# z12 and v12 summed in place in PSUM, and ScalarE's copy of the bank with P6 moved ahead of both high parts of the turned x

### Which function is being tuned?

```python
output = jnp.einsum('bni,io->bno', x, weight)
q = jnp.einsum('bni,io->bno', x, wq)
k = jnp.einsum('bni,io->bno', x, wk)
alpha = jnp.einsum('bno,bmo->bnm', q, k)
alpha = jnp.maximum(alpha, 0.0) * (adj != 0)
alpha = jax.nn.softmax(alpha, axis=1)
x = _layernorm(x + jnp.einsum('bnm,bmo->bno', alpha, output))
```

### What does the change do?

z12 (the third sum of z) is no longer written to `parts[:, 5]` but over its own bank `product[2]`, and v12 over its own bank `attended[1]`; the high part (ScalarE) and the low part (VectorE) of each are then read from PSUM. In ScalarE's steps from the fourth on, `keep(g, 1, 6)` stands ahead of both `turn_part`s, where it stood between them.

```diff
+        def z_sum(i):
+            return (parts[:, 3], parts[:, 4], product[2][:])[i]
 # ScalarE
-                nc.scalar.copy(z_block(HIGH, J, n), two_rows(parts[:, 3 + i])).then_inc(z_high, 1)
+                nc.scalar.copy(z_block(HIGH, J, n), two_rows(z_sum(i))).then_inc(z_high, 1)
...
-                nc.scalar.copy(v_block(HIGH, n, j), two_rows(parts[:, place])).then_inc(v_block_high, 1)
+                nc.scalar.copy(v_block(HIGH, n, j), two_rows(place)).then_inc(v_block_high, 1)
...
                         keep(g, 0, 1)
-                        v_added_part(g - 1, 2, 5, 0, 1)
+                        v_added_part(g - 1, 2, attended[1][:], 0, 1)
                         blocks_part(g - 1)
+                        keep(g, 1, 6)
                         if not last:
                             turn_part(0)
-                        keep(g, 1, 6)
-                        if not last:
                             turn_part(1)
 # VectorE
-                nc.vector.tensor_tensor(parts[:, 3 + i], product[Z_BANK[k]][:], parts[:, kept],
-                                        ALU.add).then_inc(z_added, 1)
+                nc.vector.tensor_tensor(z_sum(i), product[Z_BANK[k]][:], parts[:, kept], ALU.add).then_inc(z_added, 1)
...
-                nc.vector.tensor_tensor(parts[:, place], v_bank(k)[:], parts[:, kept], ALU.add).then_inc(v_added, 1)
+                nc.vector.tensor_tensor(place, v_bank(k)[:], parts[:, kept], ALU.add).then_inc(v_added, 1)
...
-                nc.vector.tensor_tensor(v_block(LOW, 0, 1), two_rows(parts[:, 5]), v_block(HIGH, 0, 1).bitcast(F32),
+                nc.vector.tensor_tensor(v_block(LOW, 0, 1), two_rows(attended[1][:]), v_block(HIGH, 0, 1).bitcast(F32),
...
-                nc.vector.tensor_tensor(z_block(LOW, 0, 1), two_rows(parts[:, 5]), z_block(HIGH, 0, 1).bitcast(F32),
+                nc.vector.tensor_tensor(z_block(LOW, 0, 1), two_rows(z_sum(2)), z_block(HIGH, 0, 1).bitcast(F32),
...
-                add_up_v(g - 1, 5, 3, 1)
+                add_up_v(g - 1, attended[1][:], 3, 1)
```

More of the change, by code:

```diff
@@ L805, in step @@
                         act.wait_ge(out_ready, R * g)
-                        v_added_part(g, 0, 4, 1, 1)
+                        v_added_part(g, 0, parts[:, 4], 1, 1)
                         for r in (2, 3):
@@ L810, in step @@
                         t_part(g + 1, 3)
-                        v_added_part(g, 1, 3, 0, 0)
+                        v_added_part(g, 1, parts[:, 3], 0, 0)
                         return
@@ L1108, in rest @@
                 fold_and_mask(g - 1)
-                add_up_v(g - 1, 3, 2, 0)
+                add_up_v(g - 1, parts[:, 3], 2, 0)
                 subtract_max(g - 1)
-                add_up_v(g - 1, 5, 3, 1)
+                add_up_v(g - 1, attended[1][:], 3, 1)
                 softmax(g - 1, False)
@@ L1189, in step @@
                 dve.wait_ge(z_low_pool, 2 * (g - 1) + 2)
-                add_up_v(g, 4, 5, 2)
+                add_up_v(g, parts[:, 4], 5, 2)
             first_step()
```

### What does the profiler show before the change?

How to read it: one execution, slowest core, us unless ns; L and a number is a source line. 1 busy time by engine, 2 the same in 40 slices (tenths; PEclk the granted TensorE clock), 3 DMA queues, 4 the chain that set the end, 5 groups by cost and what they waited for, 6 DMA issues and landing times.

```text
span 472.0 us, 9279 instructions
## 1 busy us (share of the span) xinstructions
PE 454.2 (96%) x3343; PEld 429.3 (91%) x3343; DVE 400.5 (85%) x618; ACT 262.7 (56%) x443; POOL 345.4 (73%) x292
## 2 busy tenths in 40 slices
PE   6999999999999999999999999999999999999984
PEld 4788888898999999999999999999999999889974
DVE  4889898979888897979889797989989797985766
ACT  3645444665483756647284756638375664727342
POOL 1204969888869888888969878897988888896213
PEclk9999999999999999999999999999999999999998
DMA  8934332486181734518072542608173450502222
GB/s 199 251 107 83 97 74 39 91 246 211 30 235 27 180 102 90 186 31 239 11 183 95 140 138 62 207 9 221 57 178 100 90 185 3 178 1 93 86 90 90
DMA packets 72806, 55.88 MB, mean 118 GB/s; under 512 B 20560, under 2 KB 55376, under 8 KB 72784
## 3 DMA queue, kind: packets, MB, share of 16 engines
q1 hardware_dynamic: 72336, 55.20, 43.0%
q10 hardware_dynamic: 448, 0.39, 0.3%
HBM read 38.80 MB, written 16.78 MB: 118 GB/s over the span
## 4 chain that ended last, share of the span: by engine, by line
PE 72%; DVE 13%; POOL 6%; ACT 3%; issue 3%; DMA 1%; SPq 1%; POOLq 0%; DVEq 0%; ACTq 0%
PE product L362 41%; PE attended L362 12%; PE raw_logits L415 7%; PE attended L452 7%; PE raw_logits L417 3%; POOL xT L1251 2%; POOL t_raw L1298 2%; DVE linked L1007 2%; PE raw_logits L362 1%; DVE v L933 1%; DMA x_quads<-in_x 1%; DVE halfT L849 1%; ACT x_sb L680 1%; DVE blocks L1048 1%; DVE probs L1040 1%
## 5 line engine op out<-in xcount | busy, mean ns | idle before, releaser
L1251 POOL TENSOR_TENSOR xT<-halfT,xT 128x1024 fp32r<-128x1024 f32 x30 | 79.3, 2663 | 58.8 <-ACT xT L596 58.8
L1302 POOL TENSOR_TENSOR t_split<-t_raw,t_split 128x512 fp32r<-128x512 f32 x60 | 80.5, 1354 | 20.2 <-ACT t_split L654 20.2
L362 PE MATMUL product<-t_split,m_split 128*128 128x256 f32 x720 | 93.4, 284 | 1.0
L362 PEld LDWEIGHTS product<-t_split,m_split 128*128 128x128 f32 x720 | 89.8, 191 | 4.1 <-issue 2.6
L362 PE MATMUL product<-xT,m_split 128*128 128x256 f32 (+1 forms) x588 | 80.6, 291 | 0.3 <-DVE v L883 0.3
L362 PEld LDWEIGHTS product<-xT,m_split 128*128 128x128 f32 x588 | 76.8, 191 | 3.6 <-issue 0.4
L362 PE MATMUL product<-w_split,xT 128*128 128x256 f32 (+1 forms) x468 | 76.7, 314 | 2.8 <-DVE xT L861 1.5
L362 PEld LDWEIGHTS product<-w_split,xT 128*128 128x128 f32 x468 | 66.7, 191 | 8.7 <-DVE xT L861 1.9
L642 ACT CAST zT<-parts 128x512 fp32r<-128x512 f32 x45 | 28.0, 622 | 72.0 <-DVE parts L917 71.8
L415 PE MATMUL raw_logits<-xT,zT 128*128 128x256 f32 x256 | 61.0, 329 | 0.1
L680 ACT ACTIVATE x_sb<-x_sb,shift,rstd 128x512 f32<-128x512 f32 x63 | 48.1, 811 | 22.4 <-POOL shift L1269 22.4
(11 more groups left out here) (103 smaller groups left out, 836.0 us busy)
## 6 DMA issues: line engine op xcount, KB each, us to landing
x_sb<-in_x SPq DMA_DIRECT2D x16, 1024.0 KB, 5.3
x_quads<-in_x SPq DMA_DIRECT2D x60, 256.0 KB, 4.6
out<-x_sb SPq DMA_DIRECT2D x15, 1024.0 KB, 5.0
adj_sb<-in_adj SPq DMA_DIRECT2D x128, 16.0 KB, 1.8
t_raw<-in_L_gnn_wk SPq DMA_DIRECT2D x16, 64.0 KB, 3.7
x_sb<-in_L_gnn_wq SPq DMA_DIRECT2D x2, 512.0 KB, 4.8
out<-x_sb SPq DMA_DIRECT2D x4, 256.0 KB, 2.0
x_sb<-in_L_gnn_weight SPq DMA_DIRECT2D x6, 128.0 KB, 4.2
```

The costliest lines, as they stand in the source:

```text
L362: mm = nc.tensor.matmul(bank, stationary(c, s), moving(c, t), start=(starts and c == 0 and s == t), stop=(c == last and s == LOW), skip_gr ...
L1251: nc.gpsimd.tensor_tensor(xT[:, slot, h * H:(h + 1) * H, LOW, :], halfT[:, h], xT[:, slot, h * H:(h + 1) * H, HIGH, :].bitcast(F32), ALU.s ...
L1302: nc.gpsimd.tensor_tensor(t_split[:, i, :, LOW, :], t_raw[:, i], t_split[:, i, :, HIGH, :].bitcast(F32), ALU.subtract).then_inc(t_low, 1)
```

### How fast was the old version?

| what | value |
|---|---|
| time, median of 3 (lowest to highest) | 473.42 us (473.14 to 473.74) |
| the profiled execution: time, span | 473.96 us, 472.0 us |
| granted TensorE clock | 0.997 |
| busy: TensorE matmuls, weight loads | 454.2 us (96%), 429.3 us (91%) |
| busy: VectorE, GpSimd, ScalarE | 400.5 us (85%), 345.4 us (73%), 262.7 us (56%) |
| chain that ended last: TensorE, VectorE, GpSimd, ScalarE | 72%, 13%, 6%, 3% |
| z12's low part (line 943, VectorE), x15 | 693 ns least, 1798 median, 1833 most |
| v12's low part (line 933, VectorE), x13 | 681 ns least, 682 median, 2918 most |
| GpSimd's differences into `t_raw` (line 1298), four between 254.49 and 261.36 us | 1.30, 1.30, 1.29, 1.73 us |

### What happened to the run time?

The edit saved 1.4% of the run time.

The kernel with the change took 466.62 us (median of 4 runs, 465.81 to 466.89) against 473.28 us before (4 runs, 472.97 to 473.74): a ratio of 0.9856, 95% interval 0.9839 to 0.9873. That is 6.7 us faster; 1.5 us had been forecast.

The account below looks back on a forecast made before the run. From about 200 us a ring of the other engines, at 26.95 us a step, was taken to bound the kernel, not TensorE's 26.60. 473.4 + 1.5 (longer ring) - 3 (v12's two waits) = 471.9 us, range 467.9 to 474.7.

Parts of the forecast that it names:

- The ring: Middle steps: a loop through GpSimd, ScalarE and VectorE sets 26.95 us a step against TensorE's 26.60; 0.35 us lost at P7.
- The ring's new length: Same loop after the change: 0.58 us added by the moved copy, 0.43 us off for z12, so 0.15 us longer.
- The two long v12s: VectorE's low part of v12 near 112 and 410 us: 2.8 us instead of 0.68; reading PSUM counted as 3 us saved.
- rival of 475 us: Mask's comparison on VectorE still loses to `turn_low`, costing some 0.3 us a step; no chance of its own given.
- estimate of 0.43 us: z12's low part, no longer with two SBUF operands, spares GpSimd's fourth difference: 1.73 to 1.30 us, 0.43 off the ring.
- The looser ring: Other engines' loop looser than read, so all the waits go: 467 to 468 us; no chance of its own given.

### Why was the prediction wrong?

The main cause of the gain is that VectorE's low part of v12 and GpSimd's first low part of the turned x no longer hold each other up. Before, they started within 0.04 us of each other in each of the twelve steps looked at. In ten steps GpSimd paid: its part took 2.92 to 2.95 us instead of 2.40. In two VectorE paid: v12's low part took 2.92 us instead of 0.68. With v12 summed in place in PSUM and nothing else changed the kernel took 466.01 us against 473.28: the whole gain.

In the change as made this meeting has two cures, since the new order also parts the two by 0.6 us, and that order has a price of its own. With the order alone the meeting was gone too (the pair of low parts took 4.92 us instead of 5.36), yet the kernel took 471.82 us, because the moved copy lengthens the path of the other engines; with z12 in place as well it took 466.35 us. So under the new order most of the gain needs z12 in place too; the order with v12 in place and z12 in SBUF was not run. Of the 6.3 us that TensorE loses less in the twelve steps, 3.9 come from the two steps in which v12 was held up and 2.4 from the ten between.

*The ring.* The prediction read that a ring through GpSimd, ScalarE and VectorE, not TensorE, set the middle steps at 26.95 us, and that TensorE's wait at P7 was only where this showed. That held: with the copy of P6 moved ahead alone, P7 stopped waiting, the ring went to 27.08 us, TensorE waited in front of v's P3, and the kernel took 471.82 us.

*The ring's new length.* This step failed. The prediction added 0.58 us for the moved copy and took off 0.43 us for z12, and had a ring 0.15 us longer. Measured, it is 26.65 us, 0.30 us shorter. The missing term is v12: it was priced only in the two steps where VectorE paid, as a stall of TensorE; in the other ten GpSimd paid and the ring with it. With v12 alone in place the ring ran at its own 26.40 us until TensorE held it at 26.60. In the change the pair of low parts went from 5.36 to 4.92 us, and 26.95 + 0.58 - 0.43 - 0.44 = 26.66 us. Instead of 1.5 us more, TensorE lost 2.4 us less in these steps (2.69 before, 0.30 after). That is 3.9 of the 5.3 us by which the forecast of 471.9 us missed.

*The two long v12s.* The mechanism was right, the size too small: 3 us had been counted, and the two steps were 2.09 and 2.57 us too long, 4.66 us in all. Of this 3.9 us went, and 0.75 us stayed, because the mask's comparison was held up in the last of these steps. With z12 in place alone, where the ring is not late, the two steps were only 1.68 and 1.70 us too long, so part of the 4.66 us was not v12's stall by itself; which part was not traced.

*The mask.* The rival of 475 us had the mask's comparison start just behind the low parts of the turned x and be held up in every step. The danger was real: after the change it starts 0.01 us ahead of them. Once it started 0.03 us behind, took 2.54 us, and that step was 0.75 us too long. With both sums in place and the old order it is held up for about 2 us in each of the twelve steps and costs nothing.

*z12.* The estimate of 0.43 us held: GpSimd's fourth difference went from 1.73 to 1.29 us, and under the new order z12 in place took the ring from 27.08 to 26.67 us. Which part it plays depends on the others. In place alone it brought the middle steps to 26.60 us and the kernel to 468.88 us, with the two long v12s left. With v12 in place and the old order it changed nothing (465.83 us with it, 466.01 without), since either meeting gone is enough there; with the new order it is worth 5.5 us (466.35 us with it, 471.82 without).

*The order.* It brings nothing beside the sums in place. With both sums in place the old order took 465.83 us with no loss in the 12 steps, the change 466.62 us with 1.05 us lost; the runs of the two overlap (465.75 to 465.98 and 465.81 to 466.89).

*The looser ring.* The rival of 467 to 468 us, a ring looser than it was read, came nearest in time, but not for its reason: the ring was as tight as read, and a term that had been left out shortened it.

What stays open is why VectorE was held up just in the first and the last of the twelve steps. Both stand outside the loop that runs the ten between, in the kernel before and with z12 in place alone, but nothing was run to test that.

### What carries over to other kernels?

When two engines' instructions start within a few hundredths of a microsecond of each other and one of them is sometimes several times as long, look at both in the steps where the short time is usual: the other one is paying there. Price a meeting in every step, on whichever engine it falls, and ask if that engine stands in the ring that sets the step. A wait of TensorE shows where the lateness comes out, and moving work to cure that wait can make the ring longer.

### What did the runs show of the hardware?

In these traces a VectorE instruction that subtracts two SBUF operands and a GpSimd instruction that reads SBUF held each other up, and the one that was held up has the wait inside its own duration, so no view lists it as a wait: 2.95 us against 2.40 on GpSimd, 2.92 against 0.68 on VectorE. With v12 alone in place, so that one operand lies in PSUM, the same subtraction took 0.68 us beside GpSimd in each of twelve steps, and GpSimd's low parts of the turned x 2.40 to 2.48 us. The Trainium skill says this in "SBUF — State Buffer", section "Who interferes with whom": a VectorE instruction with two SBUF inputs contends with a GpSimd instruction that reads SBUF; one with at most one does not, outside what the page calls the 2-port perf modes; and the order of issue decides who blocks. On the subtraction these traces agree, with the numbers just given.

The mask's comparison has a single int32 SBUF source and met GpSimd in the same way: 0.28 us alone, 1.9 to 2.5 us when it was held up, and about 0.1 us on GpSimd (2.54 against 2.41) when GpSimd was. Whether it ran in a 2-port mode no view here shows.

Starts this close do not tell who is held up. With the order changed and z12 in place, the comparison once stands 0.02 us behind GpSimd's start and still took 0.29 us, while GpSimd's part took 2.56 us; with the whole change it stood 0.03 us behind and took 2.54 us. The durations tell.
